# Eight-core attention + FFN kernel: statement orders on ScalarE, VectorE and TensorE in the last stage, and one reduction moved earlier

## The chip, the cores and the metric

The kernel runs on all 8 cores of one Trainium2 chip. Each core has its own slice of the tokens and all of the weights, and the cores exchange nothing. The metric is the device time of the slowest core in microseconds (us). Each core has five engines with a queue of instructions each: TensorE (PE in the rows; its weight loads stand apart as PEld), VectorE (DVE), ScalarE (ACT), GpSimd (POOL) and SyncE (SP, which here only issues transfers). An engine takes its queue strictly in order, and the engines wait for each other on semaphores.

## What is computed

`x` is (2, 2048, 512), so a core has 512 tokens, four tiles of 128. The context has 128 rows per batch. The core of the reference:

```python
x = x + attention(layernorm(x), ctx, ctx, mask, W_Q, W_K, W_V, W_O)      # 16 heads of 32
x = x + ffn(layernorm(x))

def ffn(x):                                   # 512 x 512 weight, blocks of 32 columns
    xq, xs = mx_quantize(x);  wq, ws = mx_quantize(weight)
    xd, wd = xq * xs, wq * ws                 # scales = max|block| / 7.5, values on the FP6 E2M3 grid
    return xd @ wd.T + bias
```

The FFN is a single linear layer on quantised values. All products are close to float32 accuracy: a factor is split into a "high" part that TensorE takes at full speed and a "low" remainder, and high x high, high x low and low x high are summed.

## The kernel before

Everything is laid out by hand: for each engine the code is one list of calls in the order in which the engine runs them. A `wait_ge` stands in front of an instruction, and all that comes later on that engine waits behind it.

The last stage starts when the attention output is there, and goes through four token tiles i = 0..3. The steps of a tile, with the names and lines of the profile:

- TensorE `project(i, chunks)` (L1078, matmuls L886): attention output times W_O into a PSUM bank, twelve 512-column matmuls (three for each chunk k).
- VectorE `residual(i)` (L798) adds it to x and sums the row; `x1_mean(i)` (L803) makes minus the mean.
- ScalarE `centre(i)` (L591) writes x minus mean to `x1c`, which lies in `wq_raw`.
- VectorE `x_amax(i)` (L711), `x_scl(i)` (L717), `x_rscl(i)` (L723): block maxima of the centred rows, scales and their reciprocals. The `scl` instruction is a tensor-scalar operation of 128x16 elements from SBUF to SBUF.
- GpSimd `x_over(i)` (L392): `ratio` = centred rows times reciprocal scales.
- ScalarE `round_to_grid(TILES + i)` (L509): `ratio` rounded to an 8-bit format (`grid`).
- VectorE `x1_stats(i)`, `x1_variance(i)` (L808, L623, L628), then GpSimd `x_deviation(i)` (L354) and `x_rescale(i)` (L452): the inverse deviation, which enters only through the scales.
- GpSimd `x_times(i)` (L403): `grid` times rescaled scales into `deq`, which lies in `wv_raw`.
- TensorE `xdT_rows(i)` (L879, source `wv_raw`): four transposes into a PSUM bank.
- ScalarE `x_hi(i)` (L489, written to `k_diag`, where `xdT` lies) rounds to the high part; VectorE `x_lo(i)` (L619) forms the low part.
- TensorE `feed_forward(n, part)` (L1122): part 0 is eight matmuls with the high rows, part 1 four with the low rows. Tile 3 is done in two halves of 256 columns (n = 3, 4).
- GpSimd `add_bias(i)` (L463) adds the bias to x; all four stand at the end of the GpSimd list. VectorE `output(n)` (L831) adds the FFN result, which needs both; SyncE stores.

The FFN weight goes the same quantising way tile by tile earlier on. `wf_hi_part(i)` on ScalarE and `wf_lo_part(i)` on VectorE (L619) make its high and low part; the last tile (i = 3) is done inside the last stage.

The GpSimd list of the last stage is, for i = 0..3, `x_over`, `x_deviation`, `x_rescale`, `x_times`, and then four `add_bias`.

The change also touches a place much earlier. While TensorE makes the queries (L969, four column chunks c), it also makes, from the keys laid out in `k_diag`, score maxima: `maxima(c, i)` (L984) fills one of three PSUM banks, and VectorE `row_maxima(c, i)` (L706) empties it. `maxima` number n waits until `row_maxima` number n - 3 is done. Between these VectorE runs `queries_lo(c)` (L619, `q`), which waits for ScalarE's high part of the same queries, and `w_scales(i)`, the scales of a weight tile, for which the weight `wf_raw` must have landed (`wf_in`).

Of the kernel before, what the change touches and what calls it, by code (L numbers as in the profile page):

```python
# [32 lines left out]
def attention_ffn(nc, x, ctx, mask, w_q, w_k, w_v, w_o, w_f, bias, out):  # L33
# [7 lines left out]
    TILES = TOK // P  # L41
    KC = D // P
# [17 lines left out]
    def col(c):  # L60
        return slice(c * P, (c + 1) * P)

    with ExitStack() as es:  # L63
        def sb(name, shape, dt=F32):
            return es.enter_context(nc.sbuf_tensor(name, shape, dt))

        def sem(name):
            return es.enter_context(nc.semaphore(name))
# [5 lines left out]
        wf_raw = sb("wf_raw", [P, KC, D])  # L74
# [42 lines left out]
        wf = [sb(f"wf_{s}", [P, KC, D], F32R) for s in ("hi", "lo")]  # L117
        probs_by_chunk = (wq_raw, wv_raw)
        rec = ctx_sb[:].rearrange("p (c t) -> p c t", c=KC)
        xdT = [[k_diag[:, 2 * part + slot, :, :] for slot in range(2)] for part in range(2)]  # L120
# [80 lines left out]
        wf_in = sem("wf_in")  # L201
# [72 lines left out]
        wf_hi = sem("wf_hi")  # L274
        wf_lo = sem("wf_lo")
# [211 lines left out]
        def _(act):  # L487
# [16 lines left out]
            def round_to_grid(m):  # L504
                act.wait_ge(ratio_ready, m + 1)
                if m >= 2:

                    act.wait_ge(deq_ready, m - 1)
                nc.scalar.activation(grid[:, m % 2, :], ratio[:, m % 2, :], ACT.Copy, bias=-TIE,  # L509
                                     saturate=False).then_inc(grid_ready, 1)  # L510
# [37 lines left out]
            def wf_hi_part(i):  # L548
                act.wait_ge(deqT_full, i + 1)
                copy(wf[0][:, :, col(i)], by_chunk(bank_wfT[i]), wf_hi)  # L550
# [38 lines left out]
            def centre(i):  # L589
                act.wait_ge(b_mean, i + 1)  # L590
                nc.scalar.activation(x1c[:, i, :], x1[:, i, :], ACT.Identity, bias=nmean[:, i:i + 1]).then_inc(  # L591
                    x1c_ready, 1)

            def x_hi(i):
                act.wait_ge(deqT_full, TILES + i + 1)
                if i >= 2:

                    act.wait_ge(ff_full, i - 1)
                copy(xdT[0][i % 2], by_chunk(bank_xdT[i % 2]), xdT_hi)
# [3 lines left out]
            centre(1)  # L603
            round_to_grid(TILES)
            wf_hi_part(3)
            centre(2)
            x_hi(0)
            round_to_grid(TILES + 1)
            centre(3)
            x_hi(1)  # L610
            round_to_grid(TILES + 2)
            x_hi(2)
            round_to_grid(TILES + 3)
# [3 lines left out]
        def _(dve):  # L617
# [79 lines left out]
            def queries_lo(c):  # L697
                dve.wait_ge(q_hi, c + 1)
                lo(q2[:, 1, c, :], bank_q[c % 2], q2[:, 0, c, :], q_lo)

            def row_maxima(c, i):
                n = TILES * c + i
                if n == 0:
                    dve.wait_ge(max_zeroed, 1)
                dve.wait_ge(mx_full, n + 1)
                nc.vector.tensor_reduce(row_max[:, i, c // 2, c % 2:P:DH],  # L706
                                        bank_mx[n % 3].rearrange("p (h k) -> p h k", k=P), AX_X,
                                        ALU.max).then_inc(mx_ready, 1)
# [16 lines left out]
            def w_scales(i):  # L725
                dve.wait_ge(wf_in, 16)
                block_amax(i, wf_raw[:, i, :])
                block_scl(i)
                block_rscl(i)

            def wf_lo_part(i):
                dve.wait_ge(wf_hi, i + 1)
                lo(wf[1][:, :, col(i)], by_chunk(bank_wfT[i]), wf[0][:, :, col(i)], wf_lo)

            queries_lo(0)
            for c in range(1, KC):
                row_maxima(c - 1, 0)
                row_maxima(c - 1, 1)
                queries_lo(c)
                row_maxima(c - 1, 2)  # L740
                row_maxima(c - 1, 3)
                if c < KC - 1:
                    w_scales(c - 1)
            for i in range(TILES):
                row_maxima(3, i)
            dve.wait_ge(rows_ready, 1)
# [49 lines left out]
            def residual(i):  # L796
                dve.wait_ge(wo_full, i + 1)
                nc.vector.scalar_tensor_tensor(x1[:, i, :], bank_wo[i], 1.0, x1[:, i, :], ALU.mult, ALU.add,  # L798
                                               accum_out=row_sum[:, i:i + 1]).then_inc(x1_ready, 1)

            def x1_mean(i):
                dve.wait_ge(x1_ready, i + 1)
                nc.vector.tensor_scalar(nmean[:, i:i + 1], row_sum[:, i:i + 1], -1.0 / D, None, ALU.mult).then_inc(  # L803
                    b_mean, 1)

            def x1_stats(i):
                dve.wait_ge(x1_ready, i + 1)
                nc.vector.bn_stats(stats[:, 1, i, :], x1[:, i, :]).then_inc(b_stat, 1)  # L808

            def x1_variance(i):  # L810
                variance(1, i, b_stat, b_var)

            def x_amax(i):
                dve.wait_ge(x1c_ready, i + 1)
                block_amax(TILES + i, x1c[:, i, :])
# [7 lines left out]
            def x_lo(i):  # L823
                dve.wait_ge(xdT_hi, i + 1)
                lo(xdT[1][i % 2], by_chunk(bank_xdT[i % 2]), xdT[0][i % 2], xdT_lo)
# [19 lines left out]
            x_amax(1)  # L845
            x_scl(1)
            x_rscl(1)
            residual(2)
            x1_mean(2)
            x1_stats(1)  # L850
            x1_variance(1)
            wf_lo_part(3)
            x_amax(2)
            x_scl(2)
            x_rscl(2)
            x_lo(0)
            residual(3)
            x1_mean(3)
            x1_stats(2)
            x1_variance(2)  # L860
            x_amax(3)
            x_scl(3)
            x_rscl(3)
            x1_stats(3)
            x1_variance(3)
            x_lo(1)
            x_lo(2)
            output(0)
            x_lo(3)
# [6 lines left out]
        def _(pe):  # L876
# [18 lines left out]
            def xT(i):  # L895

                pe.wait_ge(xn_ready, i + 1)
                if i == 3:
# [8 lines left out]
                             stop=True).then_inc(mask_col_full, 1)  # L907
            nc.tensor.matmul(bank_mask[:, 0:P], ones_raw[0:1, :], m_row[:], start=True,
                             stop=True).then_inc(spread_mask_full, 1)
# [5 lines left out]
                             stop=True).then_inc(before_full, 1)  # L915
# [194 lines left out]
            def feed_forward(n, part):  # L1110

                i, columns, ff = out_parts[n]
                if part == 0:
                    pe.wait_ge(xdT_hi, i + 1)
                    if n == 0:
                        pe.wait_ge(wf_lo, TILES)
                        pe.wait_ge(pv_ready, KC)
                else:
                    pe.wait_ge(xdT_lo, i + 1)
                for k in range(KC):  # L1120
                    for c in range(2 - part):
                        done = nc.tensor.matmul(ff[:, columns], xdT[part][i % 2][:, k, :], wf[c][:, k, columns],  # L1122
                                                start=part == 0 and k == 0 and c == 0, stop=part == 1 and k == KC - 1)
                if part == 1:
                    done.then_inc(ff_full, 1)

# [47 lines left out]
            project(1, range(2, KC))  # L1174
            project(2, range(1, KC))
            wf_rows(TILES - 1)
            project(3, range(2))
            xdT_rows(0)
            project(3, range(2, KC))
            feed_forward(0, 0)  # L1180
            xdT_rows(1)
            feed_forward(0, 1)
# [42 lines left out]
```

## Time and profile before

| | before |
|---|---|
| median of 3 runs | 86.1 us |
| the runs | 84.93, 86.10, 86.76 us |
| the profiled execution, its own time | 84.87 us |
| its span, slowest core (core 5) | 83.2 us |
| spans of the 8 cores | 82.8 to 83.2 us |
| PE busy | 75.2 us (90%) |
| DVE busy | 63.3 us (76%) |
| POOL busy | 43.4 us (52%) |
| ACT busy | 38.4 us (46%) |

The span runs from the first to the last instruction of a core; the time is 1.67 us more. The granted TensorE clock was 1.000 on six cores, and 0.992 and 0.993 on cores 4 and 7, where only the stretch behind the last matmul shows less than 1.00. The weights land in the first third of the span. The last stage takes the time from about 57 us to the end. Times in the rows are microseconds from the start of the span of core 5.

### The profile page before, as it was taken

The page shows a single profiled execution, that of the slowest core. Times are in us where ns is not written, and L with a number is a line of the kernel's source. Part 1 is how long each engine was busy: PE and PEld are TensorE (multiplying, and loading weights), DVE is VectorE, ACT ScalarE, POOL GpSimd, SP SyncE. Part 2 cuts the span into 40 slices and gives each one's busy share as a digit, 9 for nine tenths or more (in the row PEclk, how much of TensorE's full clock was granted, in tenths as well). Part 3 has the DMA queues.
Part 4 walks back from the last instruction along what each step waited for, and adds up shares of the span by engine and source line. Part 5 has one row for each costly group of instructions (what it writes and reads, how often), then busy time and mean ns, then how long its engine had stood idle before and what let it go on. Part 6 is the DMA issues. An engine that isn't in the chain of part 4 may idle for free. (4 is left out here: it accounts for less than half of the span.)

```text
span 83.1 us, 1392 instructions; the slowest of 8 cores (82.8 to 83.2 us)
## 1 busy us (share of the span) xinstructions
PE 75.2 (90%) x498; PEld 50.7 (61%) x498; DVE 63.3 (76%) x139; ACT 38.4 (46%) x60; POOL 43.4 (52%) x63
## 2 busy tenths in 40 slices
PE   2998999999998999999899998999998695999930
PEld 1465645688885875546555552788876483788920
DVE  2376999556699989489699999997899999733750
ACT  3322245572205099829898953532382508042000
POOL 6602340049985089993108573000287673989930
PEclk9999999999999999999999999999999999999997
DMA  0968999999894000000000000000000000000363
GB/s 10 278 106 290 360 266 365 356 305 289 246 328 93 0 0 0 0 0 0 0 8 0 0 8 0 0 0 0 0 4 4 0 0 0 8 0 0 133 245 126
DMA packets 4825, 7.96 MB, mean 96 GB/s; under 512 B 338, under 2 KB 1618, under 8 KB 4818
## 3 DMA queue, kind: packets, MB, share of 16 engines
q1 hardware_dynamic: 4816, 7.87, 31.5%
q8 instruction: 4, 0.07, 0.4%
q14 instruction: 3, 0.02, 0.1%
q10 hardware_dynamic: 2, 0.00, 0.0%
HBM read 6.82 MB, written 1.05 MB: 95 GB/s over the span
## 5 line engine op out<-in xcount | busy, mean ns | idle before, releaser
L706 DVE TENSOR_REDUCE row_max<-bank 128x4 f32<-128x512 f32 x16 | 10.3, 679 | 2.0 <-PE bank L984 2.0
L392 POOL TENSOR_TENSOR ratio<-wq_raw,rscl 128x512 f32<-128x512 f32 x4 | 4.2, 1050 | 9.9 <-DVE rscl L723 9.9
L354 POOL TENSOR_TENSOR rstd<-veps,mhalf 128x1 f32<-128x1 f32 x8 | 4.4, 550 | 8.6 <-DVE veps L628 8.6
L392 POOL TENSOR_TENSOR ratio<-wf_raw,rscl 128x512 f32<-128x512 f32 x4 | 4.2, 1048 | 8.8 <-DVE rscl L723 8.8
L984 PE MATMUL bank<-k_diag,q 128*128 128x512 f32 x16 | 7.7, 504 | 0.3 <-DVE row_max L706 0.3
L591 ACT ACTIVATE wq_raw<-x,nmean 128x512 f32<-128x512 f32 x4 | 2.9, 725 | 9.1 <-DVE nmean L803 9.1
L1122 PE MATMUL bank<-wf_hi,k_diag 128*128 128x512 f32 x16 | 5.7, 419 | 1.5 <-ACT k_diag L489 1.5
L366 POOL TENSOR_TENSOR k_diag<-k,head_rows 128x512 fp32r<-128x512 f32 x4 | 4.1, 1048 | 5.6 <-ACT k L489 5.6
L886 PE MATMUL scores<-wo_hi,xnT_hi 128*128 128x512 f32 x16 | 6.8, 423 | 0.0
L886 PE MATMUL scores<-wo_hi,xnT_lo 128*128 128x512 f32 x16 | 6.3, 396 | 0.0
L886 PE MATMUL scores<-wo_lo,xnT_hi 128*128 128x512 f32 x16 | 6.3, 395 | 0.0
L893 PE MATMUL bank<-warm_tile 128*128 128x512 bf16 x8 | 4.3, 621 | 1.5 <-DVE warm_tile L642 1.5
L1122 PE MATMUL scores<-wf_hi,k_diag 128*128 128x256 f32 (+1 forms) x24 | 5.6, 322 | 0.0
L509 ACT ACTIVATE grid<-ratio 128x512 fp8e4<-128x512 f32 x8 | 5.0, 625 | 0.5 <-POOL ratio L392 0.5
L463 POOL TENSOR_TENSOR x<-x,bias_rows 128x512 f32<-128x512 f32 x4 | 5.0, 1289 | 0.0
L409 POOL TENSOR_TENSOR wo_lo<-wo_raw,wo_hi 128x512 fp32r<-128x512 f32 x4 | 5.0, 1277 | 0.0
L489 ACT ACTIVATE q<-scores 128x512 fp32r<-128x512 f32 x4 | 2.4, 594 | 5.6 <-PE scores L969 5.6
L969 PE MATMUL scores<-xnT_hi,wq_hi 128*128 128x512 f32 x12 | 4.7, 395 | 0.0
L969 PE MATMUL scores<-xnT_lo,wq_hi 128*128 128x512 f32 x12 | 4.7, 395 | 0.0
L969 PE MATMUL scores<-xnT_hi,wq_lo 128*128 128x512 f32 x12 | 4.7, 394 | 0.0
L545 ACT ACTIVATE wv_raw<-scores,mask_bias 128x1024 f32<-128x1024 f32 x4 | 4.2, 1114 | 0.8 <-PE scores L1020 0.8
L1122 PEld LDWEIGHTS bank<-wf_hi,k_diag 128*128 128x128 f32 x16 | 2.8, 187 | 2.9 <-ACT k_diag L489 2.3
(138 smaller groups left out, 200.7 us busy)
## 6 DMA issues: line engine op xcount, KB each, us to landing
x<-in_x SPq DMA_DIRECT2D x4, 256.0 KB, 5.6
wk_raw<-in_L_xattn_W_K SPq DMA_DIRECT2D x4, 256.0 KB, 7.5
wf_raw<-in_L_ffn_weight SPq DMA_DIRECT2D x1, 1024.0 KB, 11.6
wv_raw<-in_L_xattn_W_V SPq DMA_DIRECT2D x1, 1024.0 KB, 14.3
wo_raw<-in_L_xattn_W_O SPq DMA_DIRECT2D x1, 1024.0 KB, 16.2
out_x<-x SPq DMA_DIRECT2D x3, 256.0 KB, 2.1
wq_raw<-in_L_xattn_W_Q SPq DMA_DIRECT2D x2, 256.0 KB, 8.5
wq_raw<-in_L_xattn_W_Q SPq DMA_DIRECT2D x1, 512.0 KB, 9.5
```

Of the source, the lines that this page charges most:

```text
L354: nc.gpsimd.tensor_tensor(rstd[at], veps[at], mhalf[:], ALU.pow).then_inc(rstd_ready, 1)
L392: nc.gpsimd.tensor_tensor(blocks(ratio[:, m % 2, :]), blocks(src), per_block(rscl[:, m, :]), ALU.mult).then_inc(ratio_ready, 1)
L409: nc.gpsimd.tensor_tensor(wo[1][:, c, :], wo_raw[:, c, :], wo[0][:, c, :].bitcast(F32), ALU.subtract).then_inc(wo_lo, 1)
L463: nc.gpsimd.tensor_tensor(x1[:, i, :], x1[:, i, :], bias_rows[:], ALU.add).then_inc(bias_added, 1)
L509: nc.scalar.activation(grid[:, m % 2, :], ratio[:, m % 2, :], ACT.Copy, bias=-TIE, saturate=False).then_inc(grid_ready, 1)
L545: nc.scalar.activation(probs_by_chunk[c % 2][:, 2 * two:2 * two + 2, :], bank_st[two][:], ACT.Exp, bias=mask_bias[:], scale=SCALE).then_in ...
L706: nc.vector.tensor_reduce(row_max[:, i, c // 2, c % 2:P:DH], bank_mx[n % 3].rearrange("p (h k) -> p h k", k=P), AX_X, ALU.max).then_inc(mx ...
L886: done = nc.tensor.matmul(dst, lhs(a, k), rhs(c, k), start=first and n == 0, stop=last and n == len(terms) - 1)
L893: nc.tensor.matmul(spare, warm_tile[:, 0:P], warm_tile[:], start=True, stop=True)
L969: last = nc.tensor.matmul(bank_q[c % 2], wq[a][:, k, col(c)], xnT[b][:, k, :], start=k == 0 and n == 0, stop=k == KC - 1 and n == 2)
L984: nc.tensor.matmul(bank_mx[n % 3], q2[:, 0, c, col(i)], k_diag[:, c, :, :].rearrange("p h k -> p (h k)"), start=True, stop=True).then_inc( ...
L1122: done = nc.tensor.matmul(ff[:, columns], xdT[part][i % 2][:, k, :], wf[c][:, k, columns], start=part == 0 and k == 0 and c == 0, stop=par ...
```

## The change

Five edits, none of which adds or removes an instruction:

1. ScalarE: `x_hi(0)` goes ahead of `centre(2)`, and `x_hi(1)` ahead of `centre(3)`.
2. VectorE, last stage: the statistics and variance of tile i go ahead of the residual of tile i + 1, `wf_lo_part(3)` goes ahead of `residual(2)`, and `x_lo(0)`, `x_lo(1)` go ahead of the block maxima of tiles 2 and 3.
3. VectorE, early: of the scales of weight tile 0, the block maxima go ahead of `queries_lo(1)` and the two small instructions stay behind `row_maxima(0, 3)`.
4. TensorE: the first feed-forward takes its four high x high matmuls first, waits for the high weight only, and waits for the low weight ahead of the fifth matmul.
5. TensorE: the third chunk of `project(3, ...)` goes ahead of the transposes of tile 0.

```diff
--- before.py
+++ after.py
@@ -603,11 +603,11 @@
             centre(1)
             round_to_grid(TILES)
             wf_hi_part(3)
+            x_hi(0)
             centre(2)
-            x_hi(0)
             round_to_grid(TILES + 1)
+            x_hi(1)
             centre(3)
-            x_hi(1)
             round_to_grid(TILES + 2)
             x_hi(2)
             round_to_grid(TILES + 3)
@@ -736,11 +736,17 @@
             for c in range(1, KC):
                 row_maxima(c - 1, 0)
                 row_maxima(c - 1, 1)
+                if c == 1:
+                    dve.wait_ge(wf_in, 16)
+                    block_amax(0, wf_raw[:, 0, :])
                 queries_lo(c)
                 row_maxima(c - 1, 2)
                 row_maxima(c - 1, 3)
-                if c < KC - 1:
-                    w_scales(c - 1)
+                if c == 1:
+                    block_scl(0)
+                    block_rscl(0)
+                if c == 2:
+                    w_scales(1)
             for i in range(TILES):
                 row_maxima(3, i)
             dve.wait_ge(rows_ready, 1)
@@ -845,25 +851,25 @@
             x_amax(1)
             x_scl(1)
             x_rscl(1)
-            residual(2)
-            x1_mean(2)
             x1_stats(1)
             x1_variance(1)
             wf_lo_part(3)
+            residual(2)
+            x1_mean(2)
+            x_lo(0)
             x_amax(2)
             x_scl(2)
             x_rscl(2)
-            x_lo(0)
+            x1_stats(2)
+            x1_variance(2)
             residual(3)
             x1_mean(3)
-            x1_stats(2)
-            x1_variance(2)
+            x_lo(1)
             x_amax(3)
             x_scl(3)
             x_rscl(3)
             x1_stats(3)
             x1_variance(3)
-            x_lo(1)
             x_lo(2)
             output(0)
             x_lo(3)
@@ -1113,14 +1119,18 @@
                 if part == 0:
                     pe.wait_ge(xdT_hi, i + 1)
                     if n == 0:
-                        pe.wait_ge(wf_lo, TILES)
+                        pe.wait_ge(wf_hi, TILES)
                         pe.wait_ge(pv_ready, KC)
                 else:
                     pe.wait_ge(xdT_lo, i + 1)
-                for k in range(KC):
-                    for c in range(2 - part):
-                        done = nc.tensor.matmul(ff[:, columns], xdT[part][i % 2][:, k, :], wf[c][:, k, columns],
-                                                start=part == 0 and k == 0 and c == 0, stop=part == 1 and k == KC - 1)
+                terms = [(k, c) for k in range(KC) for c in range(2 - part)]
+                if n == 0 and part == 0:
+                    terms = [(k, c) for c in range(2) for k in range(KC)]
+                for k, c in terms:
+                    if n == 0 and (k, c) == (0, 1):
+                        pe.wait_ge(wf_lo, TILES)
+                    done = nc.tensor.matmul(ff[:, columns], xdT[part][i % 2][:, k, :], wf[c][:, k, columns],
+                                            start=part == 0 and k == 0 and c == 0, stop=part == 1 and k == KC - 1)
                 if part == 1:
                     done.then_inc(ff_full, 1)
 
@@ -1174,9 +1184,9 @@
             project(1, range(2, KC))
             project(2, range(1, KC))
             wf_rows(TILES - 1)
-            project(3, range(2))
+            project(3, range(3))
             xdT_rows(0)
-            project(3, range(2, KC))
+            project(3, range(3, KC))
             feed_forward(0, 0)
             xdT_rows(1)
             feed_forward(0, 1)
```

ScalarE in the last stage, from `centre(1)` on. `wq_raw<-x1,nmean` is `centre`, `grid<-ratio` is `round_to_grid`, `k_diag<-bank6` and `bank7` are `x_hi(0)` and `x_hi(1)`. Before:

```order
L591 ACTIVATE wq_raw<-x1,nmean 128x512
L509 ACTIVATE grid<-ratio 128x512
L489 ACTIVATE wf_hi<-bank7 128x4x128
L591 ACTIVATE wq_raw<-x1,nmean 128x512
L489 ACTIVATE k_diag<-bank6 128x512
L509 ACTIVATE grid<-ratio 128x512
L591 ACTIVATE wq_raw<-x1,nmean 128x512
```

Of the change:

```order
L591 ACTIVATE wq_raw<-x1,nmean 128x512
L509 ACTIVATE grid<-ratio 128x512
L489 ACTIVATE wf_hi<-bank7 128x4x128
L489 ACTIVATE k_diag<-bank6 128x512
L591 ACTIVATE wq_raw<-x1,nmean 128x512
L509 ACTIVATE grid<-ratio 128x512
L489 ACTIVATE k_diag<-bank7 128x512
```

`x_hi(0)` has gone ahead of `centre(2)`; `round_to_grid` of tile 1 stands behind `centre(2)` in both.

VectorE in the last stage, behind the reciprocal scales of tile 1, up to the scales of tile 2. `x,row_sum` is `residual`, `wf_lo` is `wf_lo_part(3)`, `k_diag<-bank,k_diag` is `x_lo(0)`. Before:

```order
L798 SCALAR_TENSOR_TENSOR x,row_sum<-scores,x 128x512
L803 TENSOR_SCALAR nmean<-row_sum 128x1
L808 BN_STATS stats<-x 128x6
L623 BN_AGGR mv<-stats 128x2
L628 TENSOR_SCALAR veps<-mv 128x1
L619 TENSOR_TENSOR wf_lo<-bank,wf_hi 128x4x128
L711 TENSOR_REDUCE amax<-wq_raw 128x16
L717 TENSOR_SCALAR scl<-amax 128x16
```

Of the change:

```order
L814 BN_STATS stats<-x 128x6
L623 BN_AGGR mv<-stats 128x2
L628 TENSOR_SCALAR veps<-mv 128x1
L619 TENSOR_TENSOR wf_lo<-bank,wf_hi 128x4x128
L804 SCALAR_TENSOR_TENSOR x,row_sum<-scores,x 128x512
L809 TENSOR_SCALAR nmean<-row_sum 128x1
L619 TENSOR_TENSOR k_diag<-bank,k_diag 128x512
L711 TENSOR_REDUCE amax<-wq_raw 128x16
L717 TENSOR_SCALAR scl<-amax 128x16
```

The residual and mean of tile 2 have moved behind four instructions, and `x_lo(0)` has moved ahead of the block maxima.

VectorE while the queries are made, around `queries_lo(1)` (`q<-scores,q`), in one piece of the difference:

```order
 L706 TENSOR_REDUCE row_max<-bank 128x4 x2
+L711 TENSOR_REDUCE amax<-wf_raw 128x16
 L619 TENSOR_TENSOR q<-scores,q 128x512
 L706 TENSOR_REDUCE row_max<-bank 128x4 x2
-L711 TENSOR_REDUCE amax<-wf_raw 128x16
 L717 TENSOR_SCALAR scl<-amax 128x16
 L723 RECIPROCAL rscl<-scl 128x16
```

The block maxima of weight tile 0 have moved ahead of one subtraction and two row maxima; the other two instructions of the scales stand where they stood.

## Rows read from the trace of the kernel before

**Rows 1.** The page: busy time of each engine, and the chain that ended last by line.

```profile
PE 75.2 (90%) x498; PEld 50.7 (61%) x498; DVE 63.3 (76%) x139; ACT 38.4 (46%) x60; POOL 43.4 (52%) x63
...
POOL x L463 5%; POOLq L63 2%; DVEq L63 1%; POOL wv_raw L403 0%; POOLq L462 0%; DVE x L831 0%; DVEq L830 0%
```

**Rows 2.** Timeline, end: start, duration (us), engine, line, operation, [idle before <-releaser].

```profile
74.81 5.03 POOL L463 TENSOR_TENSOR x<-x,bias_rows 128x512 f32<-128x512 f32 x4
...
79.04 0.63 PE L1122 MATMUL scores<-wf_hi,k_diag 128*128 128x256 f32 x4
...
79.94 0.76 DVE L831 TENSOR_TENSOR x<-scores,x 128x256 f32<-128x256 f32 x2 [0.55 <-POOL x L463]
```

**Rows 3.** Timeline of POOL in the last stage.

```profile
61.82 1.05 POOL L403 TENSOR_TENSOR wv_raw<-grid,dscl 128x512 f32<-128x512 fp8e4 x1 [0.16 <-ACT grid L509]
63.27 1.05 POOL L392 TENSOR_TENSOR ratio<-wq_raw,rscl 128x512 f32<-128x512 f32 x1 [0.40 <-DVE rscl L723]
...
66.00 1.05 POOL L403 TENSOR_TENSOR wv_raw<-grid,dscl 128x512 f32<-128x512 fp8e4 x1
...
71.77 1.05 POOL L392 TENSOR_TENSOR ratio<-wq_raw,rscl 128x512 f32<-128x512 f32 x1
```

**Rows 4.** Timeline of DVE in the last stage.

```profile
61.98 0.92 DVE L717 TENSOR_SCALAR scl<-amax 128x16 f32<-128x16 f32 x1
...
63.10 0.63 DVE L798 SCALAR_TENSOR_TENSOR x<-scores,x 128x512 f32<-128x512 f32 x1
...
63.84 0.68 DVE L808 BATCH_NORM_STATS2 stats<-x 128x6 f32<-128x512 f32 x1
...
64.85 0.68 DVE L619 TENSOR_TENSOR wf_lo<-bank,wf_hi 128x512 fp32r<-128x512 f32 x1
65.45 0.68 DVE L711 TENSOR_REDUCE amax<-wq_raw 128x16 f32<-128x512 f32 x1
66.16 0.92 DVE L717 TENSOR_SCALAR scl<-amax 128x16 f32<-128x16 f32 x1
```

**Rows 5.** All eight `scl` instructions, by line: shortest, median, longest in ns.

```profile
L717 DVE TENSOR_SCALAR scl<-amax x8: 174/174/924, 24.9 to 70.3; 128x16 f32<-128x16 f32 x8
```

**Rows 6.** Timeline of ACT in the last stage.

```profile
63.96 0.73 ACT L591 ACTIVATE wq_raw<-x,nmean 128x512 f32<-128x512 f32 x1 [1.74 <-DVE nmean L803]
...
65.07 0.62 ACT L509 ACTIVATE grid<-ratio 128x512 fp8e4<-128x512 f32 x1
68.74 0.72 ACT L591 ACTIVATE wq_raw<-x,nmean 128x512 f32<-128x512 f32 x1 [3.04 <-DVE nmean L803]
69.37 0.58 ACT L489 ACTIVATE k_diag<-bank 128x512 fp32r<-128x512 f32 x1
```

**Rows 7.** Timeline of PE in the last stage: the three places where it stood idle.

```profile
62.92 0.66 PE L879 MATMUL bank<-ident,wv_raw 128*128 128x128 f32 x4 [0.34 <-POOL wv_raw L403]
...
65.63 0.47 PE L1122 MATMUL bank<-wf_hi,k_diag 128*128 128x512 f32 x1 [0.63 <-ACT k_diag L489]
...
70.00 0.51 PE L1122 MATMUL bank<-wf_hi,k_diag 128*128 128x512 f32 x1 [0.84 <-ACT k_diag L489]
```

**Rows 8.** Timeline while the queries are made.

```profile
22.39 0.69 DVE L619 TENSOR_TENSOR q<-scores,q 128x512 fp32r<-128x512 f32 x1 [0.64 <-ACT q L489]
...
25.48 0.60 ACT L489 ACTIVATE q<-scores 128x512 fp32r<-128x512 f32 x1 [3.12 <-PE scores L969]
25.97 0.19 PEld L984 LDWEIGHTS bank<-k_diag,q 128*128 128x128 f32 x1 [0.73 <-DVE row_max L706]
...
26.42 0.68 DVE L619 TENSOR_TENSOR q<-scores,q 128x512 fp32r<-128x512 f32 x1
...
30.91 0.69 DVE L619 TENSOR_TENSOR q<-scores,q 128x512 fp32r<-128x512 f32 x1 [0.39 <-ACT q L489]
```

**Rows 9.** The weight transfer of core 5: its issue, and size and us to landing.

```profile
8.13 0.64 SPq L317 DMA_DIRECT2D wf_raw<-in_L_ffn_weight  x1
...
wf_raw<-in_L_ffn_weight SPq DMA_DIRECT2D x1, 1024.0 KB, 10.9
```

## The prediction

> **What bounds the kernel now.** I read five views, in this order. The spans of the cores first: all eight lie within 0.4 us, so this is one schedule and no core is special. Then the page: PE is busy for 90% of the span [rows 1], which suggests that TensorE is the bound, but the same page says that the chain that ended last is almost wholly GpSimd's `add_bias` [rows 1]. Third, the timeline of the end. It shows both. The four `add_bias` run back to back from 74.81 to 79.84 (74.81 + 5.03), the last matmul ends at 79.67 (79.04 + 0.63), and the last two outputs start at 79.94, released by GpSimd [rows 2]. So GpSimd sets the end, and TensorE is only 0.17 us behind it: shortening one alone gains at most about 0.2 us. Fourth, what holds GpSimd back earlier: its list of the last stage. From `x_over(3)` at 71.77 [rows 3] to the end of the biases it works without a gap worth naming (8.07 us). So the end is the start of `x_over(3)` plus 8.07, and the question is what the change does to the start of `x_over(3)`. Fifth, the same kind of timeline for VectorE, ScalarE and TensorE, for who releases `x_over`, and for the holes of TensorE: 0.34, 0.63 and 0.84 us [rows 7].
>
> One thing in VectorE's rows decides much. The small `scl` takes 0.174 us in the median but 0.92 at the longest [rows 5]. The long ones start at 61.98 and 66.16, just behind the start of an `x_times` on GpSimd (61.82 and 66.00), and end with it: 61.98 + 0.92 = 62.90 against 61.82 + 1.05 = 62.87 [rows 3, 4]. The next `x_over` starts 0.40 us after that `x_times` (62.87 to 63.27) [rows 3], and VectorE's next large operation 0.23 us after it (62.87 to 63.10) [rows 4]. So an `scl` that comes late by a little waits for a whole `x_times`. The Trainium skill, page "SBUF — State Buffer", section "Who interferes with whom", says that a tensor-scalar operation in a two-port mode and a GpSimd instruction exclude each other for the whole instruction, and that the order of issue decides who blocks. The trace agrees, with the 0.92 us above.
>
> **The change, part by part.** I write times on the clock of the trace of before and first leave out what the early edit shifts.
>
> *Tile 2, VectorE.* `residual(2)` used to start at 63.10 [rows 4]. Now it stands behind statistics and variance of tile 1 (63.84 to 64.85 in the old rows, 1.01 us) and `wf_lo_part(3)` (64.85 to 65.45, 0.60 us) [rows 4]: 63.10 + 1.01 + 0.60 = 64.71, 1.61 us later. From `residual` to `centre` it is 0.86 us (63.10 to 63.96) [rows 4, 6], so `centre(2)` starts at 65.57 instead of 63.96.
>
> *Tile 1, ScalarE.* `x_hi(0)` no longer waits for `centre(2)` and gains. But `round_to_grid` of tile 1 still stands behind `centre(2)`. It used to start at 65.07 [rows 6]. Now it starts 0.63 us after `centre(2)` (the spacing 68.74 to 69.37) [rows 6], at 66.20, and ends at 66.82. With 0.07 us for the hand-over (my estimate), `x_times(1)` runs from 66.89 to 67.94, where it ran from 66.00 to 67.05 [rows 3]: 0.89 us late. This is the step that I think matters: a wait that was removed for `x_hi(0)` goes to `round_to_grid`, because the residual in front of the centring was moved too.
>
> *Tile 2, scales.* Block maxima start 0.75 us after `centre(2)` (its 0.73 and 0.02) and `scl` 0.71 us later (65.45 to 66.16) [rows 4, 6]: 67.03, which is 0.14 us behind the start of `x_times(1)`. So it waits, `x_over(2)` starts at 67.94 + 0.40 = 68.34, and VectorE goes on at 67.94 + 0.23 = 68.17 with the statistics of tile 2. `residual(3)` follows after 1.01 us at 69.18, `centre(3)` after 0.86 at 70.04, against 68.74 before [rows 6]: 1.30 us late.
>
> *Tile 3.* The same loop again. `round_to_grid` of tile 2 at 70.67, ending at 71.29; `x_times(2)` from 71.36 to 72.41; `scl(3)` wants to start at 70.04 + 0.75 + 0.71 = 71.50, again 0.14 us too late; `x_over(3)` starts at 72.41 + 0.40 = 72.81. Before it was 71.77 [rows 3]. So GpSimd's tail, and with it the end, moves by **+1.04 us**.
>
> *TensorE.* The third chunk of `project(3)` fills the hole in front of the transposes of tile 0, which start 0.2 us later (at 63.12), and the first feed-forward starts at about 64.6 instead of 65.6; here the high by high order pays, since `wf_lo_part(3)` ends at 64.11 + 0.68 = 64.79, under the fourth matmul. But these eight matmuls end near 66.4, and the transposes of tile 1 need `x_times(1)`, 67.94. So a new hole of 1.6 us opens. `x_hi(1)` then runs from about 68.7 to 69.28, and feed-forward 1 starts at 69.33 instead of 70.00 [rows 7]. The next transposes need `x_times(2)`, 72.41, a hole of 1.2 us. What TensorE won is spent, and its last matmul ends near 80.7, again just ahead of GpSimd (80.88). Edits 4 and 5 and `x_lo` earlier cost nothing, as they lie under this wait; without that cover they would be worth up to the 0.34 and 0.63 us of the first two holes.
>
> *The early edit.* VectorE was idle for 0.64 us ahead of `queries_lo(1)` at 22.39 [rows 8]; the block maxima (0.68) go in there, and the row maxima behind come up to 0.67 us earlier. That removes the wait of TensorE at 25.97 (0.73 us of PEld) [rows 8]. But `queries_lo(2)` needs ScalarE, which ends at 25.48 + 0.60 = 26.08, so it moves only from 26.42 to 26.11 [rows 8], and the row maxima for which TensorE waits next end 0.31 us earlier than before. TensorE had reached them 0.1 us after their end, so the gain there is about 0.39 us. It passes through ScalarE to `queries_lo(4th chunk)`, 30.91 [rows 8], for which the first score products wait; all that follows is released by these. I take **-0.39 us**. Bounds: 0, if something else holds the scores, and -0.67. The weight is there: 8.13 + 10.9 = 19.0 [rows 9], 2.7 us ahead of the new place.
>
> *Sum.* +1.04 - 0.39 = +0.65 us. The profiled execution took 84.87 us; it would take 85.5. It lies 1.2 us below the median of the three runs, 86.1, with which the result is compared, so the forecast is 86.1 + 0.65 = 86.7 us after rounding down.
>
> **Rivals.**
> - *VectorE comes first (faster side).* `scl` misses `x_times` by 0.14 us twice. If it starts first, it takes 0.17 us, and VectorE reaches `residual(3)` at 67.03 + 0.38 + 1.01 = 68.42, `centre(3)` is at 69.28, `x_times(2)` at 70.60 to 71.65 and `x_over(3)` right behind at about 71.63: 0.14 us earlier than before. With the early gain that is -0.53 us, 85.6. For it: the margin is small. Against it: both instructions hang on the same `centre`, so the margin is the same on every core, and hand-over times vary by some hundredths. It decides from 0.14 us on. By the rule of order of issue on the page "SBUF — State Buffer" (section "Who interferes with whom") of the Trainium skill, this is how it would go if `scl` were first.
> - *The change brings what its orders aim at.* TensorE's holes close (0.34, 0.63, 0.84) [rows 7] and GpSimd is released earlier as the variance of tile 1 comes 0.74 us earlier. About -1.0 in the tail with -0.39 at the head: 84.7. Against it: `centre(2)` at 65.57 in front of the rounding of tile 1 follows from the order alone. It needs the residual to be quicker than any row shows.
> - *The early gain does not get through.* A wait for weights, or ScalarE's copies of the output weight, holds the scores: +1.04, 87.1. For it: gains far from the end are often absorbed; against it: the row at 30.91 is released by the chain that moves.
> - *It doesn't do what it says.* The first-product order and the third chunk change nothing, as TensorE then waits for `x_times(1)` anyway. This is part of my forecast, and by itself is worth 0.
> - *Something larger goes wrong.* The weight lands more than 2.7 us later in some runs, and each us beyond is a us; or TensorE, idle for 1.6 us, is granted less clock. The trace shows 1.000 throughout the last stage with holes up to 0.84 us, and no row at the lower level; from below this costs nothing, from above it doubles the last 12 us.
>
> **How the numbers follow.** Forecast (+0.65) 60%; VectorE first 12%; closed holes 8%; no early gain 13%; something larger 7%. The runs shown spread from 84.93 to 86.76, wider than the effect. The range takes in the forecast, the first rival and the third, with about half a us of this spread on either side: 85.2 to 87.6. What is left out is the closed holes and the large mishaps, 15%, and some spread. 2%, about what a measurement of this kernel can tell from no change, is 1.7 us, and no case but the last reaches it by itself: faster 0.05, within 2% 0.87, slower 0.08.
>
> **What would show it.** In the changed kernel's profile, relative to `residual(0)`: `centre(2)` 1.6 us later, with an idle ScalarE ahead of it and the rounding of tile 1 behind; `x_times(1)` 0.9 us later; both `scl` of tiles 2 and 3 near 0.9 us long, ending with an `x_times`; TensorE idle for over 1 us ahead of the transposes of tiles 1 and 2, released by GpSimd; `x_over(3)` 1.04 us later. At the head: no wait at the fourth `maxima` of chunk 1, and the last stage 0.4 us earlier. I am wrong if an `scl` is short (first rival), if `centre(2)` is not late, or if the last stage starts as before (third).

## The result and the profile after

The changed kernel takes 86.7 us in the median of 21 runs (85.45 to 89.25), the kernel before 86.01 us in 21 runs beside it. The ratio is 1.0104 with a 95% interval of 1.0062 to 1.0146: about 0.9 us slower, by more than the measurement is uncertain, and by less than 2%. The ratio compares only executions in the usual, fast state; the two medians, over all 21 runs each, differ by 0.69 us.

| | before | after |
|---|---|---|
| median | 86.01 us | 86.70 us |
| profiled execution, its own time | 84.87 us | 86.39 us |
| spans of the cores | 82.8 to 83.2 us | 83.0 to 83.6 us, core 4 84.7 us |
| first row maxima to residual(0), core 5 | 36.64 us | 36.14 us |
| residual(0) to x_over(3), core 5 | 14.92 us | 15.95 us |
| residual(0) to the last pair of outputs, core 5 | 23.09 us | 24.06 us |
| those three on the other seven cores | within 0.04 us | within 0.04 us |

The last rows say more than the time does. From the first row maxima on, all eight cores keep the same schedule to a few hundredths of a us. They differ in when they get there: 20.03 us on core 5, but 21.48 on core 4, the slowest of this execution. So I read core 5 on both sides, and count from `residual(0)`, which stands at 56.85 before and at 56.17 after.

The timeline of ScalarE after, core 5; columns as in the groups ahead of the prediction:

```profile
63.09 0.60 ACT L489 ACTIVATE k_diag<-bank 128x512 fp32r<-128x512 f32 x1 [1.54 <-PE bank L885]
64.89 0.73 ACT L591 ACTIVATE wq_raw<-x,nmean 128x512 f32<-128x512 f32 x1 [1.20 <-DVE nmean L809]
65.52 0.62 ACT L509 ACTIVATE grid<-ratio 128x512 fp8e4<-128x512 f32 x1
68.00 0.60 ACT L489 ACTIVATE k_diag<-bank 128x512 fp32r<-128x512 f32 x1 [1.87 <-PE bank L885]
69.36 0.73 ACT L591 ACTIVATE wq_raw<-x,nmean 128x512 f32<-128x512 f32 x1 [0.75 <-DVE nmean L809]
```

Beside [rows 6]: `x_hi(0)` stands first now, at 63.09, but `centre(2)` comes at 64.89 after 1.20 us of idle time, and the rounding of tile 1 stands behind it at 65.52. Its input had been there since 63.63, as GpSimd's timeline shows:

```profile
61.14 1.05 POOL L403 TENSOR_TENSOR wv_raw<-grid,dscl 128x512 f32<-128x512 fp8e4 x1 [0.16 <-ACT grid L509]
62.58 1.05 POOL L392 TENSOR_TENSOR ratio<-wq_raw,rscl 128x512 f32<-128x512 f32 x1 [0.39 <-DVE rscl L723]
...
66.21 1.04 POOL L403 TENSOR_TENSOR wv_raw<-grid,dscl 128x512 f32<-128x512 fp8e4 x1 [1.77 <-ACT grid L509]
67.65 1.05 POOL L392 TENSOR_TENSOR ratio<-wq_raw,rscl 128x512 f32<-128x512 f32 x1 [0.40 <-DVE rscl L723]
...
70.68 1.04 POOL L403 TENSOR_TENSOR wv_raw<-grid,dscl 128x512 f32<-128x512 fp8e4 x1 [1.18 <-ACT grid L509]
72.12 1.05 POOL L392 TENSOR_TENSOR ratio<-wq_raw,rscl 128x512 f32<-128x512 f32 x1 [0.40 <-DVE rscl L723]
...
75.11 5.02 POOL L463 TENSOR_TENSOR x<-x,bias_rows 128x512 f32<-128x512 f32 x4
```

Beside [rows 3]: `x_times(1)` now waits 1.77 us and `x_times(2)` 1.18 us, both for ScalarE's rounding. `x_over(3)` starts at 72.12, 15.95 us after `residual(0)`, where it was 14.92. The biases behind it run without a gap, as in [rows 2].

VectorE's timeline shows the other half:

```profile
66.36 0.92 DVE L717 TENSOR_SCALAR scl<-amax 128x16 f32<-128x16 f32 x1
...
70.84 0.92 DVE L717 TENSOR_SCALAR scl<-amax 128x16 f32<-128x16 f32 x1
```

Both `scl` start just behind an `x_times` (66.21, 70.68) and end with it. With tile 1's, there are now three long ones where [rows 4] has two. TensorE, at last:

```profile
67.31 0.66 PE L885 MATMUL bank<-ident,wv_raw 128*128 128x128 f32 x4 [1.44 <-POOL wv_raw L403]
...
71.78 0.66 PE L885 MATMUL bank<-ident,wv_raw 128*128 128x128 f32 x4 [1.00 <-POOL wv_raw L403]
```

The holes of [rows 7] have moved: TensorE no longer waits for ScalarE, but 1.44 and 1.00 us for GpSimd's `x_times`.

### The profile page after: what moved, and what is told of

Its sections match the earlier page's. It is cut to its first block and busy times, and to the rows that moved or that the text cites. A ratio compares the mean times of both kernels' runs of the same rounds, so it can differ in the third digit from the quotient of the medians.

```text
span 84.7 us, 1392 instructions; the slowest of 8 cores (83.0 to 84.7 us)
## 1 busy us (share of the span) xinstructions
PE 76.2 (90%) x498; PEld 51.0 (60%) x498; DVE 64.8 (76%) x139; ACT 38.6 (46%) x60; POOL 43.3 (51%) x63
## 5 line engine op out<-in xcount | busy, mean ns | idle before, releaser
L403 POOL TENSOR_TENSOR wv_raw<-grid,dscl 128x512 f32<-128x512 fp8e4 x4 | 4.2, 1047 | 3.2 <-ACT grid L509 3.1
L489 ACT ACTIVATE k_diag<-bank 128x512 fp32r<-128x512 f32 x4 | 2.4, 598 | 7.4 <-PE bank L885 7.4
L1132 PE MATMUL bank<-wf_hi,k_diag 128*128 128x512 f32 x16 | 5.0, 415 | 0.0
L885 PEld LDWEIGHTS scores<-ident,xn 128*128 128x128 f32 x16 | 2.6, 190 | 3.7 <-DVE xn L639 2.5
L932 PE MATMUL bank<-wk_raw,ctxT 128*128 128x512 f32 x8 | 4.8, 711 | 0.0
L885 PE MATMUL bank<-ident,wv_raw 128*128 128x128 f32 x16 | 2.6, 284 | 2.4 <-POOL wv_raw L403 2.4
```

The costliest lines, as they stand in the source:

```text
L489: nc.scalar.activation(dst, src, ACT.Copy, scale=scale).then_inc(ready, 1)
L885: last = nc.tensor.transpose(dst[:, col(k)], src[:, col(k)], ident[:])
L932: return nc.tensor.matmul(bank_k, ctxT[:, k, :], wk_raw[:, k, :], start=k == 0, stop=k == KC - 1)
```

## The experiments

All ratios are to the kernel before on the same chip. The phases are the same on all cores of a run where nothing else is said; "last output" is the start of the last pair of outputs, counted from `residual(0)`.

**The early edit alone.** To the kernel before:

```diff
+                if c == 1:
+                    dve.wait_ge(wf_in, 16)
+                    block_amax(0, wf_raw[:, 0, :])
                 queries_lo(c)
...
-                if c < KC - 1:
-                    w_scales(c - 1)
+                if c == 1:
+                    block_scl(0)
+                    block_rscl(0)
+                if c == 2:
+                    w_scales(1)
```

> The kernel before with the early edit alone (block maxima of weight tile 0 ahead of queries_lo(1)). My account: the core gains 0.4 to 0.5 us between the fourth maxima of chunk 1 and residual(0), and the last stage stays as it was (14.92 us from the start of residual(0) to the start of x_over(3) on core 5 before): 0.995 of before. Rival, that the early gain is absorbed before the last stage or is only an earlier landing of the loads: residual(0) no earlier relative to the first row maxima (36.64 us before on core 5), ratio 1.000.

Measured: 36.14 us from the first row maxima to `residual(0)` on core 5, 36.10 to 36.12 on the others, so 0.50 us is gained. The last stage is unchanged: 14.93 us to `x_over(3)`, last output at 23.11 on core 5. The ratio is 0.9969 (0.9892 to 1.0045), which fits 0.994 but doesn't exclude 1.000. The phases decide it: the gain is there and arrives whole.

**VectorE's order alone.** To the kernel before, the new order of VectorE's last stage; in short:

```diff
-            residual(2)
-            x1_mean(2)
             x1_stats(1)
             x1_variance(1)
             wf_lo_part(3)
+            residual(2)
+            x1_mean(2)
+            x_lo(0)
             x_amax(2)
...
```

> The kernel before with VectorE's new order of the last stage alone; ScalarE keeps its old order. My account: centre(2) comes 1.6 us later and takes x_hi(0) and the rounding of tile 1 with it, so x_times(1) starts about 1.4 us later than before. But then scl(2) finds GpSimd idle and is short (0.17 us), so that x_over(3) comes only 0.3 to 0.4 us later than before: 15.3 us from residual(0), ratio 1.004. Rival, that the late residual(2) alone costs what the whole change costs in the tail: x_over(3) at 15.9 us, ratio 1.012 or more.

Measured: ratio 1.0267 (1.0150 to 1.0383), `x_over(3)` at 16.92, last output at 25.04: 1.95 us lost. This is far above my 15.3, and above the rival's 15.9 too. ScalarE did what I said (`x_times(1)` at 10.52 against 9.15), but both late `scl` still met an `x_times` and took 0.32 us, not 0.17. The larger part that I had missed stands in VectorE's timeline:

```profile
67.34 0.69 DVE L619 TENSOR_TENSOR k_diag<-bank,k_diag 128x512 fp32r<-128x512 f32 x1 [1.27 <-ACT k_diag L489]
67.94 0.68 DVE L711 TENSOR_REDUCE amax<-wq_raw 128x16 f32<-128x512 f32 x1
68.66 0.32 DVE L717 TENSOR_SCALAR scl<-amax 128x16 f32<-128x16 f32 x1
```

`x_lo(0)` stands ahead of the block maxima now, and waits 1.27 us for `x_hi(0)`, which ScalarE's old order puts behind `centre(2)`. `centre(2)` starts at 66.10 there, so its rows are ready by 66.85, and the block maxima start at 67.94. So VectorE's order without ScalarE's loses twice as much as the whole change: `x_hi` ahead of the centring is what takes that second loss away.

**VectorE's order undone.** The changed kernel with that edit turned back:

```diff
+            residual(2)
+            x1_mean(2)
             x1_stats(1)
             x1_variance(1)
             wf_lo_part(3)
-            residual(2)
-            x1_mean(2)
-            x_lo(0)
...
```

> The changed kernel with VectorE's old order of the last stage; the ScalarE, TensorE and early edits stay. My account: the late residual(2) is the only thing that costs, so x_over(3) comes 14.9 us after residual(0) as before, and the early gain of 0.4 to 0.5 us is seen whole: ratio 0.995 to before. Rival, that ScalarE's copies ahead of the centring delay the scales: x_over(3) later than 15.3 us, ratio 1.000 or more.

Measured: `x_over(3)` at 14.90 to 14.92 on all cores, last output at 23.03 to 23.06, and 36.1 us ahead of `residual(0)`. The ratio is 0.9997 (0.9932 to 1.0061); 0.994, which the phases give, lies inside. The tail's whole loss of the changed kernel needs VectorE's new order. ScalarE's and TensorE's orders by themselves neither cost nor gain more than 0.05 us.

**The rounding ahead of the centring.** The changed kernel, ScalarE:

```diff
             x_hi(0)
-            centre(2)
             round_to_grid(TILES + 1)
+            centre(2)
             x_hi(1)
-            centre(3)
             round_to_grid(TILES + 2)
+            centre(3)
```

> The changed kernel with one more exchange on ScalarE: the rounding of tile 1 ahead of centre(2) and that of tile 2 ahead of centre(3). My account (the rounding waits behind the centring): x_times(1) starts about 1.7 us earlier than in the changed kernel, both scl of tiles 2 and 3 find GpSimd idle and take 0.17 us, x_over(3) comes about 14.4 us after residual(0) (15.95 in the changed kernel), and the time is 1.0 us below before and 1.5 below the changed kernel: ratio 0.988 to before. Rival, that the late residual(2) itself sets x_over(3): 15.5 us or more, ratio 1.000 or more.

Measured: `x_over(3)` at 14.46 and the last output at 22.57, to 0.01 us on every core, 1.49 us earlier than in the changed kernel; `x_times(1)` 1.6 us earlier (8.41 against 10.04). The ratio is 0.9881 (0.9709 to 1.0052, few runs). GpSimd's timeline, core 5, where `residual(0)` is at 56.73:

```profile
65.14 1.05 POOL L403 TENSOR_TENSOR wv_raw<-grid,dscl 128x512 f32<-128x512 fp8e4 x1
67.46 1.05 POOL L392 TENSOR_TENSOR ratio<-wq_raw,rscl 128x512 f32<-128x512 f32 x1 [1.27 <-DVE rscl L723]
...
71.19 1.05 POOL L392 TENSOR_TENSOR ratio<-wq_raw,rscl 128x512 f32<-128x512 f32 x1 [0.70 <-DVE rscl L723]
```

`x_times(1)` waits for nothing, and the scales of tile 2 find GpSimd idle, so both `scl` take 0.17 us. Two exchanged pairs on ScalarE are worth 1.5 us. VectorE's order and its late `residual(2)` are unchanged here: `centre(2)` starts 8.71 us after `residual(0)` in both kernels. What follows on VectorE comes earlier by the length of the two stalls that are gone: `residual(3)` by 0.74 us (11.53 against 12.27), `x_over(3)` by 0.75 more. The late residual isn't free even so: GpSimd waits 1.27 us for the scales that hang on it, and `x_over(2)` starts at 10.73, where the kernel before has 10.59. But the loss at the end is there only where the rounding is queued behind the centring that waits for it.

**The same with VectorE's old order.** Both edits together: the exchange above and VectorE's last stage as before.

> The changed kernel with the roundings of tiles 1 and 2 ahead of the centrings, and VectorE's last stage in its old order. My account: x_times(1) then waits for the late variance of tile 1 as before (9.15 us after residual(0)), the scl of tile 2 meets it and takes 0.9 us, and x_over(3) starts 14.9 us after residual(0), as before; so VectorE's new order is worth 0.45 us once the rounding is free (14.46). Rival, that ScalarE's order alone made the gain: 14.46 us.

Measured, in one execution: `x_over(3)` at 14.91, the last output at 23.03 on core 1. The `scl` of tile 2 took 0.74 us and not 0.92, as it starts 0.34 us behind `x_times(1)` and ends with it. `x_times(1)` starts 9.15 us after `residual(0)`, as before, since GpSimd waits for the variance of tile 1 (core 1):

```profile
64.47 0.55 POOL L354 TENSOR_TENSOR rstd<-veps,mhalf 128x1 f32<-128x1 f32 x1 [0.70 <-DVE veps L628]
...
69.25 0.55 POOL L354 TENSOR_TENSOR rstd<-veps,mhalf 128x1 f32<-128x1 f32 x1 [1.30 <-DVE veps L628]
```

So the two orders need each other: the rounding first with VectorE's old order leaves 14.91, VectorE's new order with the rounding behind the centring gives 15.95, both together give 14.46.

**VectorE's scale first.** The changed kernel, GpSimd's `times_scales` (`m` is the number of the tile plus 4):

```diff
                 if m >= TILES:
                     pool.wait_ge(dscl_ready, m - TILES + 1)
+                if TILES < m < TILES + 3:
+                    pool.wait_ge(scl_ready, m + 2)
```

> The changed kernel, where GpSimd's x_times(1) and x_times(2) also wait for the scl of the next tile, so that VectorE's scl always comes first and never meets x_times. My account (half of the loss is that VectorE waits 0.9 us for x_times, twice): scl of tiles 2 and 3 take 0.17 us, x_times(1) starts 0.4 us later than in the changed kernel, yet x_over(3) starts 15.5 us after residual(0) (15.95 in the changed kernel), and the last output 0.45 us earlier: 23.6 us after residual(0) (24.06). Rival, that the stall is harmless because the chain runs through ScalarE and GpSimd alone: x_over(3) at 16.3 us, by the added waits, or later.

Measured on core 1, at a granted clock of 1.000: both `scl` take 0.17 us, `x_times(1)` starts at 10.54 (10.03 in the changed kernel, so the wait puts it back by 0.51), `x_over(3)` at 15.70 (15.94 in the changed kernel), the last output at 23.83 (24.05). The ratio is 1.0044 (0.9988 to 1.0100). The stall does cost: with a wait added and nothing taken away, the last stage is shorter. But only 0.24 us came back, where I had said 0.45. ScalarE's timeline shows why:

```profile
68.49 0.60 ACT L491 ACTIVATE k_diag<-bank 128x512 fp32r<-128x512 f32 x1 [2.37 <-PE bank L887]
68.98 0.71 ACT L593 ACTIVATE wq_raw<-x,nmean 128x512 f32<-128x512 f32 x1
```

The mean for `centre(3)` is there at 68.56, but `x_hi(1)`, later with `x_times(1)`, has ScalarE from 68.49 to 68.98. This wait gets back about a quarter of the 1 us. It doesn't separate the price of the stall from its own: what the two stalls alone cost isn't measured by it.

Cores 3 and 5 of this run show something else: `x_over(3)` at 15.97 and 16.07, last output at 24.47 and 24.46. On both TensorE waited 1.94 us for `x_times(1)`, and on the other six as long (1.93 to 1.95), but behind that wait they were granted less clock. The stretches of core 5; the columns are length, busy time of PE, PEld, DVE, ACT and POOL with instructions, granted clock, share and rate of the transfers:

```profile
62.00:66.00 4.00, 4.00 (x20) 2.98 (x19) 3.83 (x11) 1.26 (x3) 2.83 (x4) 1.00 0.01 2
66.00:70.00 4.00, 2.06 (x10) 1.49 (x9) 3.08 (x10) 1.25 (x3) 2.42 (x3) 0.85 0.00 0
70.00:74.00 4.00, 4.00 (x17) 3.21 (x16) 2.61 (x7) 1.48 (x3) 2.24 (x4) 0.72 0.01 4
74.00:78.00 4.00, 4.00 (x22) 3.11 (x20) 0.92 (x2) 1.68 (x3) 3.52 (x6) 1.00 0.00 0
```

and its five matmuls behind the wait, with the same five of core 1:

```profile
69.37 2.48 PE L1134 MATMUL bank<-wf_hi,k_diag 128*128 128x512 f32 x5
```

```profile
68.21 1.43 PE L1134 MATMUL bank<-wf_hi,k_diag 128*128 128x512 f32 x5
```

The means over 4 us are mixtures of the full level, 2.4 GHz, and the lower one, 1.2 GHz. The fall costs these cores 0.63 us at the last output, more than the wait had brought.

**TensorE's edits undone.** The changed kernel with the first feed-forward and `project(3)` in the old order:

```diff
-            project(3, range(3))
+            project(3, range(2))
             xdT_rows(0)
-            project(3, range(3, KC))
+            project(3, range(2, KC))
...
-                        pe.wait_ge(wf_hi, TILES)
+                        pe.wait_ge(wf_lo, TILES)
```

> The changed kernel with both TensorE edits of the last stage undone (first feed-forward in the old order with its wait for the low weight, third chunk of project(3) behind the transposes of tile 0). My account: they lie under TensorE's wait for x_times(1), so the last output stays at 24.06 us after residual(0). Rival: TensorE's order is part of the chain, the last output at 24.5 us or later.

Measured, in one execution: `x_over(3)` at 15.93 to 15.95, the last output at 24.04 to 24.08. TensorE's first feed-forward starts later, and the wait for `x_times(1)` in front of the next transposes shrinks by as much (core 1):

```profile
67.74 0.66 PE L885 MATMUL bank<-ident,wv_raw 128*128 128x128 f32 x4 [1.06 <-POOL wv_raw L403]
```

1.06 us against 1.44 with the edits. They are worth nothing in this schedule.

**The version that beats both.** The rounding ahead of the centring, and one wait more: `x_times(0)` lets the `scl` of tile 1 go first.

```diff
+                if m == TILES:
+                    pool.wait_ge(scl_ready, TILES + 2)
```

> The changed kernel with the roundings of tiles 1 and 2 ahead of the centrings, where in addition GpSimd's x_times(0) waits for the scl of tile 1, the last scl that still takes 0.92 us. My account: x_times(0) starts 0.4 us later, but VectorE is 0.75 us ahead from there, and x_over(3) starts 14.1 us after residual(0) (14.46 without this wait); the last output 22.2 us after it (22.57): ratio 0.985 to before. Rival, that the later x_times(0) delays TensorE and ScalarE by as much: x_over(3) at 14.46 us or later.

Measured: ratio 0.9822 (0.9737 to 0.9907), median 84.61 us. `x_over(3)` at 14.01, the last output at 22.13 (core 1). By line, the `scl` instructions of core 1, of which [rows 5] had the longest at 924 ns:

```profile
L719 DVE TENSOR_SCALAR scl<-amax x8: 174/175/369, 24.6 to 70.2; 128x16 f32<-128x16 f32 x8
```

The 369 ns are the early `scl` of weight tile 0, far ahead of the last stage. And GpSimd around the added wait:

```profile
62.15 1.05 POOL L405 TENSOR_TENSOR wv_raw<-grid,dscl 128x512 f32<-128x512 fp8e4 x1 [0.65 <-DVE scl L719]
63.16 1.05 POOL L392 TENSOR_TENSOR ratio<-wq_raw,rscl 128x512 f32<-128x512 f32 x1
```

GpSimd waits 0.65 us, starts `x_times(0)` 0.50 us later than without the wait, but `x_over(1)` follows at once instead of 0.40 us later, and VectorE is 0.75 us ahead (`residual(2)` at 7.05 against 7.80). Against the rounding alone it is 0.45 us to the start of `x_over(3)`, against the kernel before 1.5 us in all.

**The changed kernel once more.**

> The changed kernel once more, unaltered. The timelines give a net of +0.47 us (0.50 us gained early, 0.97 lost in the last stage), a ratio of 1.005, where the first comparison gave 1.0104 with an interval from 1.0062. If the rest came from the start of the runs, where the loads land at different moments, the ratio comes out nearer 1.005 this time, and the phases of all cores stay at 36.1 us (first row maxima to residual(0)) and 24.06 us (residual(0) to the last output). If something of the change costs another 0.4 us on every core, the ratio stays at 1.010 and a phase of some core is longer.

Measured: ratio 1.0092 (1.0034 to 1.0151), phases of all eight cores as before: 36.10 to 36.12, 15.94 to 15.95, 24.04 to 24.07. So there is no further loss in the part of the schedule that the change touches, yet the ratio did not fall to 1.005, though that lies inside its interval. The median core tells more than the slowest: over all cores of all runs its span is 83.0 us before (17 runs here) and 83.4 after (12 runs), and 83.5 in the 21 runs of the first comparison. That is 0.4 to 0.5 us, as the phases say. What is above it (0.9 us by the ratio, 0.5 by the phases) lies in the slowest core. In the profiled executions the cores differ only in how late they get to their first row maxima, 19.98 to 21.76 us in this one; of the other runs only the spans are on record. Cores more than 1 us above the median span are about as frequent in both kernels, 43 of 264 in the changed one and 67 of 456 in the kernel before. Whether the change has a part in what is left, or it is chance, stays open.

## Why the prediction was right, and where it missed

Forecast and measured, by the terms of its sum: the last stage +1.04 and +1.03 us at `x_over(3)` (+0.97 at the last output), the early edit -0.39 and -0.50, together +0.65 and +0.47. The median of 86.7 was met exactly, but partly by luck: the ratio says +0.9 us on a median of 86.01, not +0.65 on 86.1.

- *`centre(2)` 1.61 us late.* Right. It is 8.72 us after `residual(0)` (64.89 - 56.17), and was 7.11 (63.96 - 56.85).
- *The rounding behind it, `x_times(1)` 0.89 us late.* Right: 10.04 against 9.15 us. That the order on ScalarE is the cause, together with VectorE's, is shown by two experiments: the rounding put first takes the loss away and 0.5 us more with VectorE's order unchanged, and VectorE's old order takes it away with ScalarE's unchanged.
- *`scl` meets `x_times` twice by 0.14 us.* Right: 0.15 and 0.16 us behind, 0.92 us long, on all cores. The first rival, VectorE first, did not happen in any profile of this order. Forced by a wait it gave 0.24 us, but that isn't the rival: the wait puts `x_times(1)` back by 0.51 us, and `x_hi(1)` with it, into the place of `centre(3)`. Without the wait the prediction's own times leave room for it: `x_hi(1)` ends at 69.28, when this rival's `centre(3)` starts. So the 1.18 us between the forecast and this rival (1.04 and -0.14) are neither confirmed nor refuted.
- *`x_over(3)` 1.04 us late, biases and end with it.* Right. From `x_over(3)` to the outputs it is 8.11 us, 0.06 less than before.
- *TensorE's edits under the wait.* Right, with nothing lost when they are undone. The holes were 1.44 and 1.00 us by the trace, where I had 1.6 and 1.2.
- *The early edit.* This is the term that was mis-sized. I let TensorE's transposes of the row maxima come 0.39 us earlier by their weight loads. The trace of before:

```profile
28.41 0.59 PEld L994 LDWEIGHTS bank<-ident,row_max 128*128 128x128 f32 x4
28.64 0.60 PE L994 MATMUL bank<-ident,row_max 128*128 128x128 f32 x4
```

and after:

```profile
27.88 0.44 PEld L1000 LDWEIGHTS bank<-ident,row_max 128*128 128x128 f32 x4 [0.20 <-DVE row_max L706]
27.96 0.60 PE L1000 MATMUL bank<-ident,row_max 128*128 128x128 f32 x4
```

Core 5 came to its first row maxima 0.18 us earlier in the run after, so the loads gained 0.35 us but the matmuls 0.50: behind a wait the first matmul follows its load after 0.08 us, and in an unbroken stream after 0.23. All that follows takes the 0.50. One sign of this part also missed: the wait of TensorE at the fourth `maxima` of chunk 1 did not vanish. Of the 0.73 us ahead of the weight load 0.21 are left, because the moved `scl` of weight tile 0 took 0.37 us instead of 0.17 and the row maxima behind it start 0.2 us later for it; the matmuls lose 0.04 us by it. The third rival, no early gain, is excluded by the phases of all nine profiled executions with the early edit. The second, closed holes and an earlier end, needed a quick residual and indeed did not come; the nearest thing to it is the rounding put first, a different order.

The range and the direction held. What the prediction had no step for is the slowest core: a time that is the maximum of eight starts. And my account of VectorE's queue had a gap that the changed kernel hid and the experiment with VectorE's order alone uncovered: `x_lo(0)` ahead of the block maxima puts ScalarE's `x_hi(0)` on VectorE's path.

## What to carry to other kernels

When an instruction is moved back on one engine, look at the other engine for what is queued behind the instruction that waits for it: here a residual 1.6 us later cost 1 us through a rounding that needed nothing from it and stood behind it, and went with a gain of 0.5 us once the rounding stood ahead. Orders on two engines belong together: VectorE's new order alone cost 1.95 us, with ScalarE's order of this change 0.97, and with the rounding moved too it gained 0.5. Where a short VectorE operation that GpSimd can hold up becomes ready just behind a long GpSimd one (0.15 us here), try letting the short one go first by a wait. It brought 0.45 us in one order of this kernel and 0.24 in another, where it also lengthened TensorE's wait.

## What the runs showed of the hardware

- A `scl` of 0.17 us took 0.92 us when it came about 0.15 us after the start of GpSimd's `x_times`, 0.74 us when 0.34 behind, and 0.32 us when 0.75 behind; each time it ended with `x_times`. In the same place it took 0.17 us once GpSimd waited for it. The Trainium skill, page "SBUF — State Buffer", section "Who interferes with whom", states that whichever of the two is issued first has the shared ports for its whole instruction and the other blocks. The runs agree for GpSimd first; in none does a long GpSimd operation become ready while a `scl` is running. The moved `scl` of weight tile 0 meets the end of a `k_diag` operation of GpSimd; beyond the wait named above this cost nothing that the phases show:

```profile
22.16 2.04 POOL L366 TENSOR_TENSOR k_diag<-k,head_rows 128x512 fp32r<-128x512 f32 x2
...
24.02 0.37 DVE L717 TENSOR_SCALAR scl<-amax 128x16 f32<-128x16 f32 x1
```

- The schedule of the eight cores of an execution repeats to 0.06 us in each of the two phases, 60 us together, where the clock is full, but the cores get to their first row maxima between 19.64 and 22.08 us (one core of the kernel with VectorE's order undone at 23.78, at a granted clock of 0.83 from 10 to 20 us). A difference of half a us is read from phases; the time of the slowest core shows it only after many runs.
- The clock can fall behind a wait of TensorE in the last stage. The changed kernel's waits of 1.44 and 1.00 us left it at 1.00 on core 5. In the kernel with the scale first (1.94 us) 27 of 80 cores, over all its runs, have a mean clock of 0.98 or less, in that with VectorE's order alone (1.83 us) 22 of 48, in the changed kernel 4 of 168 and 6 of 96, and in the kernel before 5 of 184 and 3 of 272. These means don't say where in the run the clock was low: the kernel with the early edit alone has 9 of 96, and its last stage is that of the kernel before. In the profiles of the first two the low stretch lies behind the long wait. So the part of my last rival on the clock did happen, though not in the changed kernel more than seldom, and it cost 0.63 us rather than anything near 12. In the kernel with VectorE's order alone the phases of the cores with the lower clock were those of the others, so there the fall was hidden.
